# Task loops of a four-layer graph network written out in full, on one core

**Profile.** The page is one execution under the profiler, slowest core; times in us unless marked ns, Lnnn a source line. Parts: engine busy times, 40 slices in busy tenths (PEclk is TensorE's granted clock), DMA queues, the critical chain, the costliest instruction groups (busy, mean ns, idle before and its releaser), DMA issues. The chain is left out here.

```text
span 2752.5 us, 86859 instructions
## 1 busy us (share of the span) xinstructions
PE 2520.6 (92%) x27969; PEld 1884.4 (68%) x27969; DVE 2336.4 (85%) x9515; ACT 1804.1 (66%) x4409; POOL 1453.0 (53%) x2016
## 2 busy tenths in 40 slices
PE   5999999986999999699999999999969999999998
PEld 4888888874666665466666666666648888888886
DVE  5778777776999999688888888888859999999997
ACT  5888888874555555455555555555538777777775
POOL 1233232324777777477777777777734434444443
PEclk9999999997999999799999999999979999999998
DMA  3011010102000000100000000000000000000000
GB/s 105 28 30 29 28 30 27 30 14 88 9 9 10 10 10 9 46 10 10 10 10 10 10 10 10 10 10 10 10 6 22 24 25 23 27 23 27 23 27 23
DMA packets 73988, 60.19 MB, mean 22 GB/s; under 512 B 7888, under 2 KB 73936, under 8 KB 73936
## 3 DMA queue, kind: packets, MB, share of 16 engines
q1 hardware_dynamic: 73936, 59.54, 7.1%
HBM read 46.92 MB, written 12.58 MB: 22 GB/s over the span
## 5 line engine op out<-in xcount | busy, mean ns | idle before, releaser
L149 PE MATMUL bank<-L_w_hi,L_hT_hi 128*128 128x384 f16 x2112 | 691.7, 327 | 0.0
L151 PE MATMUL bank<-L_w_hi,L_hT_lo 128*128 128x384 f16 x2112 | 691.5, 327 | 0.0
L150 PE MATMUL bank<-L_w_lo,L_hT_hi 128*128 128x384 f16 x2112 | 691.4, 327 | 0.0
L550 ACT ACTIVATE raw_weights<-L_minus_scores,L_minus_max 128x128 f32<-128x128 f32 x1536 | 476.0, 389 | 69.5 <-DVE L_minus_max L665 67.7
L149 PE MATMUL bank<-L_hT_hi,L_w_hi 128*128 128x128 f16 x2304 | 413.4, 220 | 1.7 <-issue 1.2
L150 PE MATMUL bank<-L_hT_lo,L_w_hi 128*128 128x128 f16 x2304 | 413.3, 220 | 0.0
L151 PE MATMUL bank<-L_hT_hi,L_w_lo 128*128 128x128 f16 x2304 | 413.2, 220 | 0.0
L665 DVE CUSTOM_DVE_ANT_0 L_minus_scores<-bank,L_minus_score_bias 128x128 f32<-128x128 f32 x1536 | 347.8, 282 | 11.4 <-PE bank L834 5.9
L692 DVE TENSOR_TENSOR L_pT_lo<-bank,L_pT_hi 128x512 f16<-128x512 f32 x384 | 241.0, 682 | 126.6 <-ACT L_pT_hi L572 126.5
L1069 ACT ACTIVATE L_e<-bank,L_nmax 128x128 f32<-128x128 f32 x192 | 70.6, 368 | 365.6 <-DVE L_nmax L1154 365.6
L151 PEld LDWEIGHTS bank<-L_w_hi,L_hT_lo 128*128 128x128 f16 x2112 | 207.5, 98 | 138.2 <-issue 2.5
(11 more groups left out here) (165 smaller groups left out, 7531.3 us busy)
## 6 DMA issues: line engine op xcount, KB each, us to landing
adj_tile<-in_adj SPq DMA_DIRECT2D x320, 64.0 KB, 1.8
x<-in_x SPq DMA_DIRECT2D x64, 192.0 KB, 2.3
out<-L_result SPq DMA_DIRECT2D x64, 192.0 KB, 1.9
raw_weights<-in_L_gnn_Wq SPq DMA_DIRECT2D x2, 576.0 KB, 4.0
raw_weights<-in_L_gnn_Wk SPq DMA_DIRECT2D x2, 576.0 KB, 5.7
raw_weights<-in_L_gnn_Wv SPq DMA_DIRECT2D x2, 576.0 KB, 5.5
raw_weights<-in_L_gnn_Wl SPq DMA_DIRECT2D x2, 576.0 KB, 4.9
raw_weights<-in_L_gnn_Ws SPq DMA_DIRECT2D x2, 576.0 KB, 4.8
```

The source lines that it names most:

```text
L149: pe.matmul(out, stat[0], move[0], start=first, stop=False)
L150: pe.matmul(out, stat[0], move[1], start=False, stop=False)
L151: return pe.matmul(out, stat[1], move[0], start=False, stop=last)
L550: last = act.activation(probs[:, n_.slot(k), i, :], scores[:, i, :], ACT.Exp, bias=nmax[:, n_.slot(k), i:i + 1], scale=-1.0)
```

**Timings so far.**

- time, median of 3 runs: 2752.53 us (2752.3 to 2755.15)
- the profiled execution: 2754.08 us, its span 2752.5 us
- TensorE matmul busy: 2520.6 us (92%)
- VectorE busy: 2336.4 us (85%)
- ScalarE, GpSimd busy: 1804.1 us (66%), 1453.0 us (53%)
- mean granted TensorE clock: 0.979

**Reference program.**

```python
def reference(x, adj, ...):
    h = relu(_layernorm(x)); x = x + _L0_gnn_ref(h, adj, ...)   # 12-head attention, adjacency as bias and mask
    h = relu(_layernorm(x)); x = x + _L1_gnn_ref(h, adj, ...)   # directed layer
    h = relu(_layernorm(x)); x = x + _L2_gnn_ref(h, adj, ...)   # the directed layer twice, one after the other
    h = relu(_layernorm(x)); x = x + _L3_gnn_ref(h, adj, ...)   # 12-head attention, then an output projection
    return x

# the directed layer, per graph
u = h @ h.T / sqrt(384);  attn = softmax(u) * adj;  attn /= attn.sum(-1) + 1e-10
ctx = (attn * upper) @ (h @ Wl.T + bl) + diag(attn) * (h @ Ws.T + bs) + (attn * lower) @ (h @ Wr.T + br)
out = relu(layernorm(ctx) * gain + offset)
```

**Modification.** Both `run` functions lose the hardware loop. Every task is emitted as plain code with an integer `t`, so that `Turn._value` returns constants: all waits compare with constants and all addresses of `x` and `adj` are fixed. What each engine computes, and in what order, stays. Pieces of code that are emitted only where `t` is an integer near the start or the end of a phase keep their places.

```diff
@@ Phase.run
         for t in range(self.first):
             step(Turn(eng, self, t))
-        with eng.Fori(self.first // 2, (G - self.last) // 2) as i:
-            values = {"i": i}
-            for s in (0, 1):
-                step(Turn(eng, self, (2, s), values))
-        for t in range(self.tasks - self.last, self.tasks + self.after):
+        for t in range(self.first, self.tasks + self.after):
             step(Turn(eng, self, t))
@@ TwoLayerPhase.run
-        for t in range(self.first):
-            step(Turn(eng, self, t))
-        with eng.Fori(self.first // 2 + 1, G - 1) as i:
-            values = {"i": i}
-            step(Turn(eng, self, (2, -1), values))
-            step(Turn(eng, self, (2, 0), values))
-        for t in range(self.tasks - self.last, self.tasks + self.after):
+        for t in range(self.tasks + self.after):
             step(Turn(eng, self, t))
```

**Estimate beforehand.** TensorE was taken to set the pace in layers 2 and 3 and share it with VectorE in layer 4. Gains of 11 and 5 us make 16, less 2 given back: 14 us, so 2739 us, range 2724 to 2758 us.

**Effect.** Change in run time: -1.2%.

The written-out kernel takes 2719.64 us (median of 4 runs, 2719.24 to 2719.9) against 2752.44 us before: a ratio of 0.9878, with a 95% interval of 0.9861 to 0.9896. That is 33 us less, more than twice the forecast gain of 14 us.

What follows compares the result with a forecast made beforehand.

Steps and rivals of the forecast that it cites:

- nothing in layer 2: Layer 2's loop shows almost no turn cost: plain code did 96 matmuls in 14 us, the loop 97.
- fetching the written-out code would cost little: Queue 8's instructions grow from 27 to about 240 packets for 320 tasks; no stall expected.
- 11 us for layer 3: Layer 3, a task's first weight load: half of 21.7 us idle over 60 of 61 iterations goes, 11 us.
- 5 for layer 4: Layer 4, load before the turned output: waits of 0.97 against 0.79 us; 0.18 us times 29 iterations, 5 us.
- nothing for layer 1: Layer 1: no gain was taken.
- 2 us taken off again: About 2 us of the 16 us gain are given back, since VectorE is nearly as full.
- TensorE's busy time: Layer 4: TensorE busy 18.74 us in plain code, 18.63 in the loop; 0.6% of some 600 us, agreeing with 5 us.
- A stall of 0.2 us for each: Opposite case: each of 240 code packets stalls 0.2 us, adding 48 us, near 2787 us; slower by over 0.2%: chance 0.16.

**Why the prediction was wrong.**

The prediction was 2739 us, 14 us less than before, with a range of 2724 to 2758 us; the kernel took 2719.64 us. The direction, the place (mostly layer 3, some in layer 4, nothing in layer 2) and the expectation that fetching the written-out code would cost little held. The sizes did not, and each gain was put too low: 11 us for layer 3, where 24 came, 5 for layer 4, where 7.5 came, nothing for layer 1, where 2.6 came, and 2 us taken off again that were not lost in this way.

**The main cause of the gain.** Each engine has a hardware loop of its own here, and its turn costs time where the others wait for that engine. With 146 turns gone from each engine (142 jumps back and 4 exits) the kernel is 33 us faster, 24.1 us of them in layer 3, where the typical pair of tasks (medians) went from 7.03 + 6.61 us to 6.77 + 6.46 us, 0.41 us for each of 61 iterations. The mean pair, which has a few longer tasks in it after the change, went from 13.64 to 13.27 us. With TensorE alone written out the mean was 13.37 us and the kernel 17.6 us faster; with all but TensorE written out it was 13.55 us and the kernel 10.2 us faster. So TensorE's own turn makes 0.27 of the 0.37 us. With four tasks in a turn instead of two, every task still computing its wait values from registers, the kernel was 13.9 us faster and TensorE's idle time at the turn fell from 21.7 to 10.7 us: it goes by the turn and not by the task. The trace shows the turn: a compare-and-branch of 208 ns between the last matmul of a pair and the first weight load of the next, and the gap from matmul to matmul was 0.458 us with it and 0.172 us without.

**The step that failed: half of the gap was taken to stay.** For layer 3 the forecast read 21.7 us of idle weight loads, one per iteration, and took half, 11 us, as what a new task would cost anyway. The same row after the change is 0.9 us: the idle time was all the loop's. What a new task costs anyway was visible in the trace of the kernel before, in the other task of the pair: 0.195 us on average from its last product to the next matmul, against 0.458 at the turn. The difference, 0.26 us times 61, is 16 us. To compare a gap with its neighbour of the same kind in the same loop is better than a share chosen by feel.

**A term that was missing: the other engines' turns in layer 3.** The forecast looked only at TensorE's gap at its own turn. TensorE also waited in the other task of each pair for GpSimd's low part of the right values, 0.222 us from matmul to matmul, and with the other engines written out this fell to 0.168 us. In all 0.09 us per pair came from them, 5.5 us over 61 iterations. Two waits of the weight loads in layer 3 show it, before (1168 to 1990 us):

```profile
PEld bank L1338 <- POOL L_right_lo L1014: 48.2, 121, 0.5
...
PEld bank L1291 <- ACT L_h L1059: 10.4, 60, 0.2
```

and after (1168 to 1970 us):

```profile
PEld bank L1328 <- POOL L_right_lo L1004: 40.3, 121, 0.6
...
PEld bank L1281 <- ACT L_h L1049: 0.3, 1, 0.3
```

The wait for ScalarE's `L_h` came once per iteration, stayed with TensorE alone written out (10.1 us) and with VectorE alone (10.9), and went with all but TensorE written out (0.4). A wait that comes in only one task of each pair could have been read as a hint at another engine's turn. Which of ScalarE, GpSimd and SyncE makes how much of the 0.09 us was not tried; VectorE alone took 0.04 us off the typical pair.

**Layer 4: right place, size off.** The forecast took 0.18 us per iteration from the difference of two waits, 5 us. Layer 4 gained 7.5 us, since its pair went from 21.24 to 21.01 us. VectorE sets the pace there. With VectorE alone written out the pair was 21.07 us, with TensorE alone 21.17 us: VectorE's turn cost 0.17 us and TensorE's 0.07. The TensorE wait that the forecast used is that of a follower and shows only part of it. Nor did TensorE's busy time support the 5 us, as the forecast had it (18.74 us of 20 in plain code, 18.63 in the loop): the two stretches held 294 and 269 matmuls of different parts of a task, and after the change two such stretches, both plain code, still differ, 18.73 and 18.80 us. The turn was to be read on VectorE itself, where the task with the turn has 0.42 us from one instruction to the next and the other task 0.31:

```profile
2405.58 0.22 DVE L697 RECIPROCAL L_rsum<-bank 128x12 f32<-128x12 f32 x1
2405.89 0.23 DVE L704 SCALAR_TENSOR_TENSOR L_rnorm<-L_rsum,weight_unscale,L_keep 128x12 f32<-128x12 f32 x1
```

```profile
2416.07 0.22 DVE L697 RECIPROCAL L_rsum<-bank 128x12 f32<-128x12 f32 x1
2416.49 0.23 DVE L704 SCALAR_TENSOR_TENSOR L_rnorm<-L_rsum,weight_unscale,L_keep 128x12 f32<-128x12 f32 x1 [0.19 <-DVE L_rsum L697]
```

Over the whole layer the task after a turn loses 0.10 us between these two instructions and 0.07 us between two later ones (lines 644 and 713), together the 0.17 us that writing VectorE out brought. VectorE's branch itself, 56 ns, ran under a vector instruction of 0.55 us; in each of the two gaps stands a register addition for a wait value (line 64). So on VectorE a turn shows as arithmetic that no longer hides under earlier instructions, once per turn. Branch and arithmetic were not tried apart there.

**Layer 1: nothing expected, 2.6 us came.** Its pair went from 9.17 + 9.07 us to 9.07 + 9.07. Neither TensorE alone (9.15 + 9.07) nor all the others alone (9.14 + 9.07) brought that: the loops that stay keep most of the cost, which fits turns of several engines that lie side by side. (From first to last task the layer took 573.45 us with all but TensorE written out, as little as after the whole change, but that is its last five intervals, plain code in every kernel, which ranged from 45.0 to 49.2 us between the kernels' executions.) The alternation was in the trace of the kernel before, in the starts of any instruction that each task has once. Had all four layers been read like this, the upper bound would have been clear: 0.1, 0.04, 0.42 and 0.25 us between the two tasks of a pair in layers 1 to 4, though in layer 3 part of it is the difference between two kinds of task.

**The 2 us given back did not appear where they were expected.** The forecast took them off because VectorE is nearly as full as TensorE. VectorE was busy for 19.10 of 20 us in layer 4 after the change and 19.14 before, and the pair gained all of its 0.23 us. Some 3 us were lost in layers 2 and 3, by longer tasks that are told next.

**Code to fetch: right in size.** The instruction queues brought 404 packets instead of 52, 5.1 MB instead of 0.64, where about 240 packets were forecast for the larger queue (223 came). A stall of 0.2 us for each would have put the time near 2787 us. In layer 4 next to nothing of the kind shows: its tasks take 10.50 us each, all but one of 10.70. In layers 2 and 3 a few tasks are longer by 0.05 to 0.35 us, 7 of 50 in layer 2 and 14 of 118 in layer 3, at irregular places; before the change none was longer than its like by more than 0.06 us. Summed over the deviations they make some 1 us in layer 2 and 2 us in layer 3. In the longest (7.28 us instead of 6.93) VectorE sat idle for 0.46 us between two of its own instructions:

```profile
932.17 0.18 DVE L1127 BATCH_NORM_AGGREGATE L_mean_var<-L_bn 128x2 f32<-128x6 f32 x1 [0.46 <-DVE L_bn L1123]
```

The other kernels tell whose code it is. With TensorE alone written out queue 8 brought the same 223 packets and there was no longer task at all. With VectorE alone written out queue 8 brought 27 packets as before and queue 14 110, and the longer tasks were back, nearly all at the same task numbers (in layer 2 six of the seven, by 0.10 to 0.32 us). So they come with VectorE's written-out program, and TensorE's code cost nothing that can be seen. (Queue 8 brings TensorE's code, as only kernels with TensorE written out have the 223 packets.) In the row above the 0.46 us begin after VectorE's own instruction of line 1123 had ended, with no other engine named, which fits waiting for code; that was not tried by itself. The Trainium skill, page "Runtime: NRT & Kernel Launch", section "Instruction fetch mechanics", says that code comes in blocks of 256 instructions whose fetch is mostly hidden and is sequential, and that a taken branch stalls when its target is outside the window of two pages. The trace agrees on the first: 223 packets of 16 KB for queue 8, and at most some 3 us lost in all. On the second it shows that a turn costs even where nothing is fetched again: before the change the queues brought 52 packets for all 146 iterations of every engine, none of them between 1178 and 2000 us, and each of TensorE's turns in layer 3 still took 0.27 us.

**Layer 2: right.** The turn is there, with the same branch of 208 ns on TensorE, and costs next to nothing: the mean pair is 13.89 us before and 13.90 after. Without the longer tasks it is 13.88 and 13.86 us, so the turns cost at most 0.03 us per pair, less than 1 us in the layer. TensorE waits at that place for VectorE in both tasks (0.45 and 0.43 us from matmul to matmul in one pair before), so the branch runs within a wait.

**What to carry to other kernels.**

A hardware loop costs each engine its own turn, here 0.27 us on TensorE in layer 3 and 0.17 us on VectorE in layer 4, where the others wait for them. Short bodies feel it (3% of a 13.6 us pair), and twice the body brings almost half of what writing everything out brings. To size it before a change, compare the length of the iteration's first task with that of the next one on the pacing engine, or the gap at the turn with the same gap where no turn is, and take all of the difference; check for each layer which engine paces, for a turn that lies inside another wait cost next to nothing here (layer 2).

**What the runs showed of the hardware that was not expected.**

TensorE's compare-and-branch took 208 ns in 139 of 142 taken turns (to within 1 ns) and 76 ns at the four exits, VectorE's 56 ns, ScalarE's and GpSimd's 45 ns, each in nearly all of its taken turns. The Trainium skill, page "Advanced Engine Details and Errata", section "Control Flow Timing", gives about 108 ns for it; the trace differs by engine, with about twice that on TensorE and half of it on the others, and the measurement decides. Wait values computed in registers, by contrast, cost little away from the turn: in the run with four tasks per turn the pair without a turn took 6.81 + 6.47 us in layer 3, where plain code takes 6.77 + 6.46, and the tasks without one in layer 4 took 10.50 us as in plain code.
